# Chunked attention: q written densely and spread by DMA into its zero-padded stationary tile

**Trace summary.** One profiled execution on the slowest core, in us unless ns is written; L12 is line 12 of the kernel. 1 busy time (PEld: TensorE's weight loads), 2 busy tenths in 40 slices (PEclk: granted clock), 3 DMA queues, 4 the chain that ended last, 5 costly groups with the idle time before them and its releaser, 6 DMA issues.

```text
span 1390.9 us, 37612 instructions
## 1 busy us (share of the span) xinstructions
PE 1304.6 (94%) x14360; PEld 1087.9 (78%) x14360; DVE 1244.4 (89%) x2349; ACT 1124.5 (81%) x2058; POOL 983.4 (71%) x907
## 2 busy tenths in 40 slices
PE   5799999999999999999999999999999999999983
PEld 4688888887887888888888888888788788788872
DVE  5789999999999999999999999999999999999982
ACT  3688887978879887887978879887887978788773
POOL 3376776777777777767777777777777777677764
PEclk7999999999999999999999999999999999999997
DMA  3323343433424334442533434343442533443232
GB/s 98 80 72 102 104 127 99 125 115 104 152 80 143 108 99 123 123 130 77 162 96 89 150 96 131 103 121 108 117 152 62 162 107 80 143 121 112 81 115 75
DMA packets 105746, 154.49 MB, mean 111 GB/s; under 512 B 14432, under 2 KB 48224, under 8 KB 105568
## 3 DMA queue, kind: packets, MB, share of 16 engines
q1 hardware_dynamic: 105568, 152.10, 37.2%
HBM read 84.94 MB, written 33.55 MB: 85 GB/s over the span
## 4 chain that ended last, share of the span: by engine, by line
PE 48%; ACT 23%; DVE 17%; issue 9%; POOL 1%; DMA 0%; ACTq 0%; DVEq 0%; SPq 0%; POOLq 0%
PE qk_bank L687 18%; PE vy_bank L757 7%; PE o_bank L779 6%; ACT v_sb L477 6%; DVE v_sb L631 6%; PE vy_bank L687 6%; PE s_bank L712 5%; DVE q_sb L589 4%; PE t_bank L726 4%; ACT pt_hi L543 3%; ACT k_dense L517 3%; ACT out_sb L488 2%; DVE stats L642 2%; DVE row_max L575 2%; ACT q_sb L526 2%
## 5 line engine op out<-in xcount | busy, mean ns | idle before, releaser
L435 POOL TENSOR_TENSOR z_sb<-y_sb,x_sb 128x512 f32<-128x512 f32 x128 | 165.3, 1292 | 188.4 <-DVE y_sb L603 188.4
L393 POOL TENSOR_TENSOR probs<-probs,row_inv 128x512 f32<-128x512 f32 x256 | 267.6, 1045 | 7.5 <-DVE row_inv L625 7.4
L631 DVE TENSOR_TENSOR v_sb<-vy_bank,v_sb 64x256 f16<-64x256 f32 x512 | 216.1, 422 | 60.2 <-ACT v_sb L477 55.1
L505 ACT ACTIVATE probs<-probs 128x512 f32<-128x512 f32 x256 | 161.7, 631 | 130.2 <-DVE probs L612 127.7
L425 POOL TENSOR_TENSOR ctx_lo<-ctx_raw,ctx_hi 128x512 fp32r<-128x512 f32 x128 | 162.0, 1287 | 125.5 <-ACT ctx_hi L451 125.5
L779 PEld LDWEIGHTS o_bank<-pt_hi,v_sb 128*128 128x128 f16 x4096 | 186.6, 98 | 45.6 <-issue 33.8
L779 PE MATMUL o_bank<-pt_hi,v_sb 128*128 128x64 f16 x4096 | 216.7, 194 | 5.1 <-DVE pt_lo L618 3.4
L526 ACT ACTIVATE q_sb<-qk_bank,q_bias 64x512 f16<-64x512 f32 x256 | 173.6, 678 | 59.1 <-PE qk_bank L687 56.9
L712 PEld LDWEIGHTS s_bank<-k_sb,q_sb 128*128 128x128 f16 x3072 | 194.2, 98 | 30.5 <-issue 0.5
L712 PE MATMUL s_bank<-k_sb,q_sb 128*128 128x128 f16 x3072 | 214.1, 219 | 0.0
L687 PE MATMUL qk_bank<-ctx_hi,w_hi 128*128 128x512 f32 x512 | 185.6, 444 | 27.9 <-DVE q_sb L589 21.7
(11 more groups left out here) (67 smaller groups left out, 2818.7 us busy)
## 6 DMA issues: line engine op xcount, KB each, us to landing
ctx_raw<-in_ctx_dram SPq DMA_DIRECT2D x64, 512.0 KB, 4.9
k_sb<-k_dense SPq DMA_DIRECT2D x512, 64.0 KB, 2.6
x_sb<-in_x_dram SPq DMA_DIRECT2D x64, 512.0 KB, 5.4
mask<-in_mask_Bx1x_ff_dram SPq DMA_DIRECT2D x64, 256.0 KB, 4.6
out_dram<-out_sb SPq DMA_DIRECT2D x64, 256.0 KB, 5.1
out_dram<-w_rows SPq DMA_DIRECT2D x64, 256.0 KB, 6.5
w_rows<-in_L_xattn_W_in_dram SPq DMA_DIRECT2D x3, 256.0 KB, 5.6
w_rows<-in_L_xattn_W_out_dram SPq DMA_DIRECT2D x1, 256.0 KB, 6.4
```

The costliest lines, as they stand in the source:

```text
L393: pool.tensor_tensor(p3, p3, inv, ALU.mult).then_inc(normed, 1)
L435: pool.tensor_tensor(z_sb[:, v % UB, g, :], y_sb[y % 2][:, :], x_sb[v % 2][:, g, :], ALU.add) \
L631: ins = dve.tensor_tensor(dst, src, hi, ALU.subtract)
```

**Timings so far.**

| | before |
|---|---|
| median of 3 runs | 1392.3 us (1387.44 to 1393.08) |
| the profiled execution's own time | 1393.66 us |
| its span in the profile | 1390.9 us |
| TensorE busy | 1304.6 us, 94% |
| VectorE busy | 1244.4 us, 89% |
| ScalarE busy | 1124.5 us, 81% |
| GpSimd busy | 983.4 us, 71% |
| DMA queue q1 | 152.10 MB, 37.2% of 16 engines' span |
| mean granted TensorE clock | 0.983 |

**Reference program.**

```python
qh, kh, vh = proj(x, Wq, bq), proj(ctx, Wk, bk), proj(ctx, Wv, bv)   # the call passes ctx for q, k and v
scores = einsum('bnqhd,bnkhd->bnhqk', qh, kh) * scale + where(mask > 0, 0, -1e9)   # within a chunk
attn = softmax(scores)
out = einsum('bnhqk,bnkhd->bnqhd', attn, vh).reshape(N, T, C) @ W_out.T + b_out
out = out.transpose(0, 2, 1) * masks + residual
out = (out - mean_over_T) * rsqrt(var_over_T + 1e-5)
```

**Patch.** ScalarE and VectorE write q into `q_dense`, all 128 partitions in one instruction for each part and channel group, with tokens 32 bytes apart. The layout of `q_sb` has the column of the padded tile outermost, then chunk, then group, so that two DMAs a unit copy it in runs of 2 KB; the score matmul takes its stationary columns from it with that stride. The matmul waits for `q_spread` in place of `q_lo_done`. The projections of q and k, the split of the context and its load each run one step sooner (-6, -8, -13 in place of -5, -7, -12). Three output tiles move into `w_t` to make room.

```diff
-        q_sb = [sb(f"q_sb{i}", [P, 2, G, CU, 2 * CHUNK], F16) for i in range(2)]
+        q_dense = sb("q_dense", [P, 2, CHUNK, CU, G], F16)
+        q_sb = [sb(f"q_sb{i}", [P, 2, 2 * CHUNK, CU, G], F16) for i in range(2)]
...
-        out_tiles = [sb(f"out_sb{i}", [P, UNIT], F32)[:, :] for i in range(UB * G // 2)]
+        out_tiles = [sb("out_sb0", [P, UNIT], F32)[:, :]]
+        out_tiles += [w_t[:, 4 * m:4 * m + 4, :].rearrange("p a c -> p (a c)") for m in range(1, 4)]
...
         def qk_of(at, lag=0):
-            return at.item(-5 + lag, 1, SB, UNITS * 4)
+            return at.item(-6 + lag, 1, SB, UNITS * 4)
+
+        def q_part(part, g):
+            return q_dense[:, part, :, :, g].rearrange("p t c -> p c t")
+
+        def q_bank():
+            return qk_bank[:, :].rearrange("p (c t) -> p c t", t=CHUNK)
...
         def ctx_load_of(at):
-            return at.item(-12, 4, UB, UNITS)
+            return at.item(-13, 4, UB, UNITS)
         def ctx_split_of(at, lag=0):
-            return at.item(-7 + lag, 4, UB, UNITS)
+            return at.item(-8 + lag, 4, UB, UNITS)
...
# SyncE
+                if j is not None and j % 4 == 3:
+                    spread_q = v = j // 4
+                    if v < 2:
+                        sp.wait_ge(q_zeroed, v + 1)
+                    waits += [(q_lo_done, UB * G, (v + 1) * G, 1), (scored, SB, (v - 1) * SU, 1)]
...
+                if spread_q is not None:
+                    v = spread_q
+                    for up in range(2):
+                        rows = slice(64 * up, 64 * up + 64)
+                        cols = slice(CHUNK * up, CHUNK * up + CHUNK)
+                        sp.dma_start(q_sb[v % 2][rows, :, cols, :, :].rearrange("p s t c g -> p s (t c g)"),
+                                     q_dense[rows, :, :, :, :].rearrange("p s t c g -> p s (t c g)")) \
+                          .then_inc(q_spread[v % 2], 16)
...
# ScalarE
-                        wait(act, at, scored, SB, (v - 1) * SU)
-                        for up in range(2):
-                            rows, cols = slice(64 * up, 64 * up + 64), slice(CHUNK * up, CHUNK * up + CHUNK)
-                            ins = nc.scalar.activation(
-                                q_sb[v % 2][rows, HI, g, :, cols],
-                                qk_bank[rows, :].rearrange("p (c t) -> p c t", t=CHUNK), ACT.Identity,
-                                bias=q_bias[rows, g:g + 1])
-                        ins.then_inc(qk_hi_done, 1)
+                        wait(act, at, q_spread[(v - 1) % 2], UB // 2, (v + 1) // 2, 16 * 2)
+                        nc.scalar.activation(q_part(HI, g), q_bank(), ACT.Identity, bias=q_bias[:, g:g + 1]) \
+                            .then_inc(qk_hi_done, 1)
...
# VectorE
-                    for up in range(2):
-                        rows, cols = slice(64 * up, 64 * up + 64), slice(CHUNK * up, CHUNK * up + CHUNK)
-                        ins = dve.scalar_tensor_tensor(
-                            out=q_sb[v % 2][rows, LO, g, :, cols],
-                            in0=qk_bank[rows, :].rearrange("p (c t) -> p c t", t=CHUNK),
-                            scalar=q_bias[rows, g:g + 1], in1=q_sb[v % 2][rows, HI, g, :, cols],
-                            op0=ALU.add, op1=ALU.subtract)
-                    ins.then_inc(q_lo_done, 1)
+                    dve.scalar_tensor_tensor(out=q_part(LO, g), in0=q_bank(), scalar=q_bias[:, g:g + 1],
+                                             in1=q_part(HI, g), op0=ALU.add, op1=ALU.subtract).then_inc(q_lo_done, 1)
...
# TensorE
-                        wait(pe, at, q_lo_done, UB * G, (v + 1) * G)
+                        wait(pe, at, q_spread[v % 2], UB // 2, v // 2 + 1, 16 * 2)
...
-                                    dst, q_sb[v % 2][:, a, g, chunk, :],
+                                    dst, q_sb[v % 2][:, a, :, chunk, g],
```

More of the change, by code:

```diff
@@ L60 @@
 W_ORDER = (W_K, W_Q, W_V, W_OUT)
-FIRST = -12
+FIRST = -13
 LOOP_AT = 27
@@ L196, in build @@
         k_spread = [sem(f"k_spread{i}") for i in range(2)]
+        q_spread = [sem(f"q_spread{i}") for i in range(2)]
         stored = [sem(f"stored{i}") for i in range(UB * G)]
@@ L325, in step @@
                     waits += [(k_lo_done, UB * G, v * G + g + 1, 1), (scored, SB, (v - 1) * SU, 1)]
+                spread_q = None
+                if j is not None and j % 4 == 3:
[3 more added lines that the diff above has]
+                    waits += [(q_lo_done, UB * G, (v + 1) * G, 1), (scored, SB, (v - 1) * SU, 1)]
                 v_ctx, v_mask, v_x = ctx_load_of(at), mask_load_of(at), x_load_of(at)
@@ L461, in _ @@
                 if k == 1:
-                    split_context(At(0, -7))
+                    split_context(At(0, -8))
             act.wait_ge(b_loaded, 32)
@@ L519, in step @@
                     else:
-                        if at.fixed and at.b == 0 and v < 2 and g == 0:
-                            act.wait_ge(q_zeroed, v + 1)
-                        wait(act, at, scored, SB, (v - 1) * SU)
-                        for up in range(2):
-                            rows, cols = slice(64 * up, 64 * up + 64), slice(CHUNK * up, CHUNK * up + CHUNK)
-                            ins = nc.scalar.activation(
-                                q_sb[v % 2][rows, HI, g, :, cols],
-                                qk_bank[rows, :].rearrange("p (c t) -> p c t", t=CHUNK), ACT.Identity,
-                                bias=q_bias[rows, g:g + 1])
-                        ins.then_inc(qk_hi_done, 1)
+                        wait(act, at, q_spread[(v - 1) % 2], UB // 2, (v + 1) // 2, 16 * 2)
+                        nc.scalar.activation(q_part(HI, g), q_bank(), ACT.Identity, bias=q_bias[:, g:g + 1]) \
+                            .then_inc(qk_hi_done, 1)
                 v = ctx_split_of(at)
```

**Forecast.** TensorE was taken as the bound, waiting only 9.2 of 322 us; removing the 3.9 us wait for q and roughly a third of the rest saves 5.5 us in 322, about 22 over 1,300, giving 1370 us, range 1340 to 1460.

**Effect.** The kernel now needs 18.6% more time.

The changed kernel takes 1650.33 us (median of 4 runs, 1648.36 to 1653.44) against 1392.43 us for the kernel before: a ratio of 1.186 (95% interval 1.183 to 1.190), 258 us slower. The forecast was 1370 us in a range of 1340 to 1460. The mean granted TensorE clock was nearly the same in both profiles, 0.981 against 0.983.

The account below looks back on a forecast made before the run.

Parts of the forecast that it names:

- the cost of a q instruction: On ScalarE and VectorE: 128 partitions cost what a half-partition instruction did (678, 747 ns), so 87 and 96 us leave them.
- a gain of the helpers: Engines other than TensorE: no gain of theirs can return much more than about 3% of the span, or 40 us.
- The way to slower: Score matmuls' stationary q loads, 32 bytes between columns: 54 ns each, 166 us, about 1535 us; one chance in three, mostly milder.
- The sooner steps: VectorE's heaviest step, with v, statistics, mask and a q half, loses its q half to a lighter one; not priced separately.
- The copies of q: Copies between SBUF tiles, 512 KB a unit: about a step between subtraction and scores, DMA queue taking 37% of its engines' time.
- The work meant to be saved: Halved q instructions: 128 x 0.68 = 87 us leave ScalarE and 128 x 0.75 = 96 us leave VectorE.

**Why the prediction was wrong.**

**Main cause.** ScalarE and VectorE wrote q in f16 with 32 bytes between neighbouring elements, and that made each q instruction three and a half times as long: 2.48 us in place of 0.69 on ScalarE, 2.42 in place of 0.74 on VectorE. With only those writes packed, and q then not where the score matmul means it, the kernel took 1433.6 us; with the writes as made it took 1650.3. That is 217 of the 258 us lost. On ScalarE the stride of the write alone changed. VectorE also reads the high part with the same stride, and no run separates its read from its write.

**The step that failed.** It is the cost of a q instruction. The prediction held that one instruction of 128 partitions costs what one of 64 did, "the same elements per partition", and so took 87 us from ScalarE and 96 us from VectorE. For packed writes that holds: they took 687 and 741 ns with 128 partitions against 678 and 747 with 64. But the prediction carried the duration over to a write with another stride. It did mention, without a price, that strided writes could give back the halved work; they did more than that. In place of saving 183 us of engine time the change added 144 on ScalarE (317.3 against 173.6) and 118 on VectorE (309.7 against 191.4).

**Why it reached the end.** The prediction rightly saw TensorE as the bound and the q subtraction as what it waited for. TensorE projects q and k into a single bank; ScalarE reads it, then VectorE, and only then may TensorE write the next projection. That loop of three engines grew to 6.7 us (2.5, 2.4 and 1.6 us and what lies between) for a step of 5.1, and TensorE's wait for VectorE's q went from 21.7 to 202.4 us. In the q steps the bound moved from TensorE to that loop: a gain of the helpers could return at most 3%, but a loss of theirs had no such limit.

**The way to slower.** The prediction named the stride, and put its price of 166 us on the stationary load; by that the time would have been about 1535 us. It was the other way round. With only the load packed the kernel took 1638.7 us, 12 less than as made (8 by the ratios to the kernel before); with packed writes and a strided load it took 3 more than with both packed. Both are small beside the 217 us of the writes. A strided load takes 148 ns where a packed one takes 98, but 12 score matmuls with their loads went only from 0.67 to 0.75 us: of 50 ns more for each load, about 7 ns show.

**What kind of stride is dear.** ScalarE's q instruction took 0.69 us packed, 0.83 with 4 bytes between neighbours, 2.6 with 16 and 2.48 with 32 (4 and 16 are from a single run). So the price does not grow with the distance all the way: it is complete at 16 bytes at the latest, where each element falls in another 16-byte stretch. The Trainium skill ("SBUF — State Buffer", section "Door 1: The DMA port swizzle") says that each access that crosses to a new 16-byte line pays. The runs agree as far as they go. The same section calls a stride of up to 8 bf16 elements, 16 bytes, free; here writes of f16 at that stride took the full 2.6 us, and the measurement decides. A stride of 8 bytes was not tried, so where between 4 and 16 bytes the full price sets in is not shown.

**The sooner steps.** The change runs the projections of q and k, the context split and the context load one step sooner. The prediction counted that as a help: VectorE's fullest step loses a q item to a lighter one. Alone in the kernel before they made it 97 us slower (1489.1 us). The context split, one step sooner, stands ahead of ScalarE's v evictions; it puts its own 1.06 us, and with short q instructions another 0.78 us of waiting for the v projection, on a path that goes on through VectorE's v subtractions to the output projection in the same bank. With both strides packed and the split put behind the v evictions TensorE's idle time at the output projection fell from 63.2 to 6.3 us, and the kernel from 1430.5 to 1382.7. That shows the split's step and place to be worth 48 us in the packed kernel. The mask instruction, 1.05 us with the sooner steps and 0.41 without, is still slow in that last kernel, where TensorE waits 19.7 us for it against 3.8 before. How the 97 us of the sooner steps in the kernel before divide between the split, the mask instruction and the two half-partition q instructions was not taken apart.

**What was right.** The copies of q, 512 KB a unit, did not bind: with all of them in place, packed writes, and the split behind v, the kernel was 0.8% faster than before (1382.7 against 1392.7 us). The work meant to be saved was also worth something: with the sooner steps in both, dense packed q with its copies took 1430.5 us against 1489.1 for half-partition writes. For packed writes with the split left behind v the forecast of 1370 us would have been 1% low, but that is not the change that was forecast, and no layout tried here has packed writes, long DMA runs and q in the right place at once.

**What to carry to other kernels.**

Carry a duration from a row to another instruction only if the access pattern is the same: count, type, memory and stride of every operand, the output too. Before a layout is chosen for the sake of long DMA runs, look at what the compute engines must then write element by element; here they did it on the path, while the DMA queue worked beside it. When work is moved by a step, read the order of each engine's step again: what it now stands ahead of, and whether it waits for something produced in the same step.

**What the runs showed of the hardware.**

- A ScalarE instruction that writes 128x512 f16 from PSUM took 0.69 us with packed writes, 0.83 us with 4 bytes from one element to the next, 2.6 us with 16 and 2.48 us with 32. VectorE's subtraction, which also reads an f16 input with the stride of its output, took 0.74, 0.8, 2.5 and 2.42 us.
- A stationary load of 128 f16 columns took 98 ns packed and 148 ns with the columns 32 bytes apart.
- A small VectorE instruction took two and a half times as long beside a GpSimd instruction. In the kernel before, the mask instruction takes 409 ns (median of 64) and starts after GpSimd's product of the probabilities has ended:

```profile
715.44 1.04 POOL L393 TENSOR_TENSOR probs<-probs,row_inv 128x512 f32<-128x512 f32 x1
...
716.82 0.41 DVE L654 TENSOR_SCALAR masked<-mask 128x512 bf16<-128x512 f32 x1
```

  With the sooner steps it meets that product and takes about 1.08 us. From the timeline of the kernel with the sooner steps and both strides packed:

```profile
738.65 1.05 POOL L418 TENSOR_TENSOR probs<-probs,row_inv 128x512 f32<-128x512 f32 x1
...
738.90 1.08 DVE L665 TENSOR_SCALAR masked<-mask 128x512 bf16<-128x512 f32 x1
...
740.24 0.38 PE L714 MATMUL s_bank<-masked,neg_w 128*128 128x512 bf16 x1 [0.25 <-DVE masked L665]
```

  It starts 0.25 us after GpSimd's instruction and ends 0.28 us after that one has ended, and TensorE waits for it: 19.8 us over that kernel, 3.8 in the kernel before. The Trainium skill ("SBUF — State Buffer", section "Who interferes with whom") says that VectorE in a mode with two ports, which a `tensor_scalar` can enter, and GpSimd exclude one another for a whole instruction. The order of the times agrees: the mask instruction ends only after the product. But no run changed only which of the two instructions run side by side, so the cause is not shown.
